# First expert layer of a four-layer network: one block of 64 units over four samples, the gate by Silu

### Which function is being tuned?

```python
def _L0_ffn_ref(x, gate_w, dense_1_w, dense_1_b, dense_2_w, dense_2_b):
    def swiglu(x):                                  # ALPHA = 1.702, LIMIT = 9.0
        g, v = (x[..., 0::2], x[..., 1::2])
        g = jnp.clip(g, None, LIMIT)
        v = jnp.clip(v, -LIMIT, LIMIT)
        return g * jax.nn.sigmoid(ALPHA * g) * (v + 1)
    xf = x.reshape(B * L, D)
    gate = xf @ gate_w
    weights, sel = jax.lax.top_k(gate, k=TOP_K)     # TOP_K = 2
    weights = jax.nn.softmax(weights, axis=-1)
    h = jnp.einsum('ecd,td->tec', dense_1_w, xf) + dense_1_b[None]
    h = swiglu(h)
    y = jnp.einsum('edf,tef->ted', dense_2_w, h) + dense_2_b[None]
    y_sel = jnp.take_along_axis(y, sel[:, :, None], axis=1)
    out = jnp.einsum('tkd,tk->td', y_sel, weights)
    return out.reshape(B, L, D)

x = x + jnp.tanh(g_ffn[0]) * _L0_ffn_ref(_layernorm(x, axis=-1), ...)
```

### Which lines change?

The two blocks become one with 64 units over four samples, which loads and splits the weights once. The first two samples' normalization, transposes and logits stay ahead of the units, in another order; those of the other two, their logits, choice and weights are put between units 7 and 29. Transposed rows of samples 2 and 3 go through the ring S. ScalarE computes Silu of 1.702 times the gate, which is 1.702 times the wanted product; GpSimd divides the second weights by 1.702 once and has no work in the units. The turned weights and three of the four samples' bias sums are copied out of PSUM by ScalarE; VectorE adds the first sample's biases after its fourth expert. VectorE's order in a unit is value clip, gate clip of unit `j + 2`, product, and then the weighted sum.

```diff
-    def __init__(self, b, name, src, ring):
-        self.b, self.core, self.name, self.src, self.ring = b, b.core, name, src, ring
+    def __init__(self, b, name, src, ring, later=None):
+        self.b, self.core, self.name, self.src = b, b.core, name, src
+        self.rings = [ring, ring, later or ring, later or ring]
         self.s_st = b.sem(name + "_st")
         self.s_mv = b.sem(name + "_mv")
...
+        mm.then_inc(self.rings[u].full, 1)

     def scalar_hi(self, a, u):
-        bank = self.ring.read(a, (self.name, u))
+        bank = self.rings[u].read(a, (self.name, u))
...
                                      t.stage[32 * m:32 * m + 32, part, u % 2, :]).then_inc(att.s_q[n % att.slots], 16)


-def block_experts0_half(core, h):
...
+def block_experts0(core):
+
+
+    core.half(None)
+    with ExitStack() as mem, Block(core, "e0") as b:
...
-        comb = sb("combine", [P, HALF * NT, E0])
+        comb = sb("combine", [P, PAIR * NT, E0])
-        norm = Norm(b, "norm", core.x, core.n)
-        turn = Turn(b, "turn", norm)
+        lead = Lead(b, "lead", core.x, b.D, b.S)
...
-        units = [(u, e, s) for u in range(HALF) for e in range(E0) for s in range(2)]
+        s_w2 = b.sem("w2")
+        units = [(u, e, s) for u in range(PAIR) for e in range(E0) for s in range(2)]
+        n_units = len(units)
         b1, _ = COL["b1"]
+        acc = lambda u: core.toks(core.x1, u)
...
-            turn.tensor(pe)
-            bank = b.S.fill(pe, "logits")
+            def logits(h):
+                bank = b.S.fill(pe, ("logits", h))
+                for u in range(HALF * h, HALF * h + HALF):
...
-            pe.wait_ge(s_comb, 1)
-            pe.wait_ge(s_ld[2], 32)
-            for u in range(HALF):
+            def turned_weights(u):
+                pe.wait_ge(s_comb, u // HALF + 1)
...
+            self_bank = [None]
+            lead.tensor(pe, 0)
+            lead.tensor(pe, 1)
+            lead.ready(pe, 0)
+            hidden(0)
+            hidden(1)
+            logits(0)
+            hidden(2)
+            pe.wait_ge(s_w2, 1)
+            for j in range(3, n_units + 3):
+                if j < n_units:
                     hidden(j)
-                if j == 3:
-                    second_biases(pe)
+                if j == 9:
+                    turned_weights(0)
+                    turned_weights(1)
+                if j in (11, 12):
+                    second_biases(j - 11)
+                if j in (13, 16):
+                    lead.tensor(pe, 2 + (j > 13))
+                if j == 19:
+                    logits(1)
+                if j in (25, 26):
+                    turned_weights(j - 23)
+                if j in (28, 29):
+                    second_biases(j - 26)
                 down(j - 3)
...
-            turn.scalar(a)
-            for c in range(E0 // 2):
...
+            def turned_weights(u):
...
+            def second_biases(u):
...
+            w_hi(0)
+            lead.scalar_hi(a, 0)
+            w_hi(1)
+            lead.scalar_hi(a, 1)
...
-                a.activation(sg[:, j % 4, :], gc[:, j % 4, :], ACT.Sigmoid, scale=1.702).then_inc(s_sg, 1)
+                a.activation(sg[:, j % 4, :], gc[:, j % 4, :], ACT.Silu, scale=1.702).then_inc(s_sg, 1)
                 bank = b.A.read(a, ("h", j))
                 a.activation(vc[:, j % 4, :], bank, ACT.Identity, bias=bv[:, e, s:s + 1]).then_inc(b.A.free, 1)
+                if j in (0, 2):
+                    w_hi(2 + j // 2)
+                if j == 1:
+                    weights01(0)
+                if j == 9:
+                    turned_weights(0)
+                    turned_weights(1)
+                if j == 13:
+                    b.S.done(a, ("bias", 0))
+                    second_biases(1)
+                if j in (13, 16):
+                    lead.scalar_hi(a, 2 + (j > 13))
+                if j == 20:
+                    weights01(1)
+                if j in (25, 26):
+                    turned_weights(j - 23)
+                if j in (28, 29):
+                    second_biases(j - 26)
...
-            for j, (u, e, s) in enumerate(units):
-                g.wait_ge(s_sg, j + 1)
-                g.tensor_tensor(sg[:, j % 4, :], sg[:, j % 4, :], gc[:, j % 4, :], ALU.mult).then_inc(s_t, 1)
+            lead.gpsimd(g, 0)
+            lead.gpsimd(g, 1)
+            w_lo(0)
+            w_lo(1)
+            g.wait_ge(s_ld[2], 32)
+            g.tensor_scalar(w2[:, :, :], w2[:, :, :], 1.0 / 1.702, None, ALU.mult).then_inc(s_w2, 1)
+            w_lo(2)
+            w_lo(3)
+            lead.gpsimd(g, 2)
+            lead.gpsimd(g, 3)
...
+            def combined(h):
...
+            def combine(u, e):
+                if e == 0:
+                    v.wait_ge(s_comb, u // HALF + 1)
+                bank = b.O.read(v, ("y", u, e))
+                if e:
+                    b.O.done(v, ("y", u, e - 1))
+                elif u:
+                    b.S.done(v, ("bias", u))
...
+            def late_biases():
...
+            def finish(u):
...
-            v.wait_ge(s_w01, 1)
...
-                    src = b.S.read(v, ("bias", u))
-                    ins = v.tensor_copy(acc[:, 0:NT, :], src.rearrange("p (t d) -> p t d", t=NT))
-                    ins.then_inc(b.S.free, 1)
...
-            for u in range(HALF):
-                bank = b.S.read(v, ("wt", u))
-                v.tensor_copy(wt[:, NT * u:NT * u + NT, :], bank[0:E0, :].rearrange("p (t d) -> p t d", t=NT))\
-                    .then_inc(b.S.free, 1)
-            n = len(units)
-            for j in range(n + 3):
-                if j >= 4 and units[j - 4][2]:
+            logits(0)
+            choose(0)
+            for j in range(n_units + 4):
+                if j < n_units:
+                    clip_value(j)
+                if j + 2 < n_units:
+                    clip(j + 2)
+                if j < n_units:
+                    hidden(j)
+                if j == 2:
+                    combined(0)
+                if 5 <= j and units[j - 4][2]:
                     combine(*units[j - 4][:2])
-                if j + 2 < n:
-                    clip(j + 2)
-                if j < n:
-                    b.A.done(v, ("h", j))
-                    v.tensor_scalar(vc[:, j % 4, :], vc[:, j % 4, :], -8.0, 10.0, ALU.max, ALU.min).then_inc(s_vc, 1)
-                    v.wait_ge(s_vc, j + 1)
-                    v.wait_ge(s_t, j + 1)
-                    if j >= 3:
-                        wait_y(v, j - 3)
-                    v.tensor_tensor(hid[:, j % 3, :], sg[:, j % 4, :], vc[:, j % 4, :], ALU.mult).then_inc(s_h, 1)
-            combine(*units[n - 1][:2])
+                if j == 11:
+                    late_biases()
+                if j >= 20 and j % 16 == 4:
+                    finish(j // 16 - 1)
+                if j in (7, 10):
+                    lead.vector_stats(v, 2 + (j > 7))
+                if j in (9, 12):
+                    lead.vector_apply(v, 2 + (j > 9))
+                if j in (14, 17):
+                    lead.vector_lo(v, 2 + (j > 14))
+                if j == 19:
+                    logits(1)
+                    choose(1)
+                if j == 22:
+                    combined(1)
+            finish(PAIR - 1)
...
```

More of the change, by code:

```diff
@@ L391, in tensor @@
         pe.wait_ge(self.s_n, u + 1)
-        bank = self.ring.fill(pe, (self.name, u))
+        bank = self.rings[u].fill(pe, (self.name, u))
         for i in range(NT):
             mm = pe.transpose(bank[:, i * P:(i + 1) * P], self.rows(u)[:, i, :], self.core.K("ident"))
-        mm.then_inc(self.ring.full, 1)
+        mm.then_inc(self.rings[u].full, 1)
     def scalar_hi(self, a, u):
-        bank = self.ring.read(a, (self.name, u))
+        bank = self.rings[u].read(a, (self.name, u))
         a.activation(self.core.nh4[:, u, :], bank, ACT.Copy).then_inc(self.s_hi, 1)
     def vector_lo(self, v, u):
-        bank = self.ring.read(v, (self.name, u))
+        bank = self.rings[u].read(v, (self.name, u))
         v.wait_ge(self.s_hi, u + 1)
         v.tensor_tensor(self.core.nl4[:, u, :], bank, f32(self.core.nh4[:, u, :]), ALU.subtract)\
-            .then_inc(self.ring.free, 1)
+            .then_inc(self.rings[u].free, 1)
     def ready(self, pe, u):
-        self.ring.done(pe, (self.name, u))
+        self.rings[u].done(pe, (self.name, u))
 class Attend:
@@ L1485, in _ @@
                                      t.stage[32 * m:32 * m + 32, part, u % 2, :]).then_inc(att.s_q[n % att.slots], 16)
-def block_experts0_half(core, h):
-    core.half(h)
-    with ExitStack() as mem, Block(core, "e0" + "ab"[h]) as b:
+def block_experts0(core):
+    core.half(None)
+    with ExitStack() as mem, Block(core, "e0") as b:
         sb = core.sb(mem, b.name + "_")
@@ L1503, in block_experts0_half @@
         gc = sb("gate_clipped", [P, 4, T])
-        sg = sb("gate_sigmoid", [P, 4, T])
+        sg = sb("gate_silu", [P, 4, T])
         vc = sb("value", [P, 4, T])
         hid = sb("hidden", [P, 3, T])
```

(161 more changed lines are left out.)

### What does the profiler show before the change?

One profiled execution on the slowest core, in us unless ns is written; L12 is line 12 of the kernel. 1 busy time (PEld: TensorE's weight loads), 2 busy tenths in 40 slices (PEclk: granted clock), 3 DMA queues, 4 the chain that ended last, 5 costly groups with the idle time before them and its releaser, 6 DMA issues. The chain is left out here.

```text
span 1587.7 us, 19461 instructions
## 1 busy us (share of the span) xinstructions
PE 1227.5 (77%) x6812; PEld 791.3 (50%) x6812; DVE 968.3 (61%) x2320; ACT 642.8 (40%) x1049; POOL 440.9 (28%) x345
## 2 busy tenths in 40 slices
PE   5786897895798888989865785497598977776984
PEld 4343676774344454544433544363466655554433
DVE  2763797896778759666534554564454543556644
ACT  1464442443266555555632352254322211332660
POOL 1222454552135425333432032215100000003112
PEclk9998797897699999998976678667878875776995
DMA  5211002001744243434001810470100000001100
GB/s 171 52 41 58 23 1 69 12 1 41 170 121 132 94 105 95 107 81 120 1 1 28 238 40 1 113 193 0 45 1 15 0 1 1 12 12 40 33 21 27
DMA packets 56655, 92.04 MB, mean 58 GB/s; under 512 B 14255, under 2 KB 19711, under 8 KB 56047
## 3 DMA queue, kind: packets, MB, share of 16 engines
q1 hardware_dynamic: 56559, 90.80, 21.2%
HBM read 56.03 MB, written 27.49 MB: 53 GB/s over the span
## 5 line engine op out<-in xcount | busy, mean ns | idle before, releaser
L2372 DVE TENSOR_REDUCE s_score_max<-banks 128x1 f32<-128x512 f32 x256 | 166.4, 685 | 83.7 <-PE banks L2031 83.1
L2227 ACT ACTIVATE s_weights<-banks 128x512 f32<-128x512 f32 x256 | 141.2, 595 | 128.5 <-PE banks L2049 128.0
L2031 PE MATMUL banks<-s_k_stack,s_q_stack 96*128 96x512 f32 x256 | 116.8, 467 | 38.8 <-DVE s_score_max L2372 21.5
L2328 POOL TENSOR_TENSOR s_masked<-s_weights,consts 128x512 f32<-128x512 f32 x64 | 82.1, 1282 | 231.0 <-ACT s_weights L2227 230.9
L286 POOL TENSOR_TENSOR rstd<-var_eps,consts 128x4 f32<-128x4 f32 (+1 forms) x30 | 29.4, 990 | 380.8 <-DVE var_eps L268 380.8
L2049 PE MATMUL banks<-s_q_stack,s_k_stack 104*128 104x512 f32 x256 | 116.8, 462 | 9.2 <-ACT s_weights L2227 4.2
L311 PE MATMUL banks<-consts,x_norm 128*128 128x128 f32 x112 | 29.5, 423 | 100.4 <-DVE x_norm L293 100.4
L2049 PEld LDWEIGHTS banks<-s_q_stack,s_k_stack 104*128 104x128 f32 x256 | 50.2, 198 | 82.1 <-ACT s_weights L2227 56.4
L2031 PEld LDWEIGHTS banks<-s_k_stack,s_q_stack 96*128 96x128 f32 x256 | 53.1, 208 | 68.3 <-DVE s_score_max L2372 40.6
L311 PEld LDWEIGHTS banks<-consts,x_norm 128*128 128x128 f32 x112 | 19.4, 211 | 112.8 <-DVE x_norm L293 110.0
L2054 PE MATMUL banks<-s_weights,consts 128*32 128x512 f32 x512 | 69.1, 612 | 0.3 <-ACT s_inv_sums L2234 0.3
(11 more groups left out here) (574 smaller groups left out, 3390.9 us busy)
## 6 DMA issues: line engine op xcount, KB each, us to landing
s_q_stack<-qk_scratch SPq DMA_DIRECT2D x48, 256.0 KB, 4.1
s_k_stack<-qk_scratch SPq DMA_DIRECT2D x48, 256.0 KB, 6.3
qk_scratch<-normT_hi SPq DMA_DIRECT2D x26, 256.0 KB, 2.0
qk_scratch<-normT_lo SPq DMA_DIRECT2D x26, 256.0 KB, 2.3
w1a_q_stack<-qk_scratch SPq DMA_DIRECT2D x24, 256.0 KB, 4.5
w1b_q_stack<-qk_scratch SPq DMA_DIRECT2D x24, 256.0 KB, 4.5
qk_scratch<-w1a_proj_parts SPq DMA_DIRECT2D x16, 256.0 KB, 5.9
qk_scratch<-w1b_proj_parts SPq DMA_DIRECT2D x16, 256.0 KB, 6.6
```

What stands on the lines that cost most here:

```text
L2031: pe.matmul(bank, qs[0:STK, n % 3, lane, t * P:t * P + P], ks[0:STK, n % 3, lane, :], start=True, stop=True)\
L2227: a.activation(weights(i)[:, lane, :], bank, ACT.Exp, scale=scale).then_inc(b.A.free, 1)
L2328: g.tensor_tensor(pm[:, i % 2, :, :], weights(i)[:, :, kt * P:(kt + 1) * P], core.K("mask").unsqueeze(1).to_broadcast([P, 4, P]), ALU.mult ...
L2372: v.tensor_reduce(mx[:, n % 2, t, lane:lane + 1], bank, AX, ALU.max).then_inc(b.D.free, 1)
```

### How fast was the old version?

| | |
|---|---|
| time, median of 3 runs | 1582.6 us (1582.47 to 1585.49) |
| profiled execution: time, span of the trace | 1589.32 us, 1587.7 us |
| granted TensorE clock, mean | 0.827 |
| PE busy | 1227.5 us (77%) |
| PEld busy | 791.3 us (50%) |
| DVE busy | 968.3 us (61%) |
| ACT busy | 642.8 us (40%) |
| POOL busy | 440.9 us (28%) |

### What was predicted before the run?

VectorE was taken to set the pace in the steady units. Gains of 8 + 13 + 4 + 4 = 29 us, less 2 us, gave 27 us and 1555.6 us; predicted 1555 us, range 1546 to 1566.

### What happened to the run time?

Run time went up by 1.0%.

The changed kernel takes 1598.64 us (median of 4 runs, 1596.06 to 1601.78), the kernel before 1582.53 us (median of 4, 1578.26 to 1585.49). The ratio is 1.0105, 95% interval 1.0074 to 1.0135: it is slower by about 16 us, where 27 us of gain were forecast.

A forecast was written before the change was run, and what follows sets the result against it.

The forecast's parts named there:

- VectorE sets the pace in the units: Steady units, 200 to 215 us: VectorE, not GpSimd, sets the pace, busy 14.39 of 15.00 us.
- taking GpSimd off makes a pair 0.24 us shorter: Units: without GpSimd's product a pair loses 0.24 us, so 64 units lose about 8 us.
- The value clip is held up by GpSimd: Units: the value clip takes 0.66 us in one unit of a pair, 0.42 in the other, through contention with GpSimd.
- The seam between the blocks: From 253 to 297 us, between the blocks: 44.0 us, VectorE busy for 31.05; one stream shortens it but does not remove it.
- 13 us idle: Seam between the blocks: VectorE's idle 13 us go with one stream.
- 4 us of copies and contention: Seam: copies moved to ScalarE, and small VectorE work no longer against GpSimd's weight split, give some 4 us.
- 4 us at the first head: First head: hidden units start before the logits and TensorE no longer waits 2.90 us for combine weights; 4 us gained.
- 2 us taken back for new stalls and table switches: Loss of 2 us: stalls around units 16 to 20, and Silu/Sigmoid table switches at 1.28 us each.
- The way to end slower: Units: if Silu and Identity share no ScalarE table, 64 units cost 83 us more, near 1638 us; chance of slower 0.04.

### Why was the prediction wrong?

The main cause of the measured outcome is the order of VectorE's queue, which the change altered together with all else. Before, VectorE began its pass over a unit with the weighted sum, and then clipped the gate two units ahead. Now that clip stands ahead of the product and the sum last. TensorE's next down projection needs the PSUM bank (a buffer for its products) that the sum frees, the matmuls of the next gate stand behind that projection, and the clip waits for them. With the clip ahead of the sum this is a closed ring, and a pair of units takes 6.62 us where it took 5.04: 1.58 us more in a steady pair, which over 32 pairs would make about 50 us. With the sum put back to the start of the pass, and all else of the change kept, a pair takes 4.56 us and the kernel 1545.5 us, against 1598.6 as changed and 1583.0 before. With the gate clip moved behind the sum instead, a pair takes 4.80 us and the kernel 1553.7. With the sum alone moved to the end in the old kernel, a pair takes 7.08 us and that kernel 1640.5 us (one run).

One count sorts all five kernels. In VectorE's queue the last gate clip ahead of the sum of a pair belongs to the fifth unit after that pair in the three kernels where a pair takes 5.04, 4.56 and 4.80 us, and to the sixth in the two where it takes 6.62 and 7.08. So the wrong order puts one more unit of TensorE and its clip into the ring, 2.28 us in the changed kernel's trace (from one clip to the next, 331.12 to 333.40). By an estimate from these numbers the ring without it takes 6.62 - 2.28 = 4.34 us, less than the 4.56 us that TensorE is busy with a pair when it has no gap.

Point by point:

- *VectorE sets the pace in the units, so taking GpSimd off makes a pair 0.24 us shorter.* This step failed. It priced VectorE's instructions and took their order as free. VectorE's busy time did fall, from 4.83 to 4.41 us a pair, and the pair grew by 1.58 us. In the diff the sum stands in another place of the loop; I read it as the same work. The size was off as well: with the sum first a pair is 0.48 us shorter, twice what I gave, and VectorE no longer sets the pace there; over 15 us in mid-stream TensorE is busy for 15.00 us and VectorE for 14.26.
- *The value clip is held up by GpSimd: 0.66 us in one unit of a pair, 0.42 in the other.* The traces bear it out as a size: all 64 clips of the changed kernel took 26.9 us, 0.42 us each, with GpSimd out of the units. In the trace before, the long clip, from 207.33 us, starts under a GpSimd product of 206.30 to 207.71 us, and the short one, from 205.41, under none. The page SBUF — State Buffer of the Trainium skill (section SBUF: two separate sides) says that VectorE and GpSimd share a pair of ports as an exclusive lock. The traces agree with that. It was not isolated by a run of its own.
- *The seam between the blocks, 13 us idle and 4 us of copies and contention, and 4 us at the first head.* The direction held, and the total was too small. With the sum at the start of the pass the expert block ends at 333.4 us, 42.1 us earlier than the 375.5 before; 32 pairs at 0.48 us less make 15.4 us of that, which leaves about 27 us for seam and head, net of what the change added elsewhere in the block, where I had 21 less 2. Of these terms the runs show only the head apart: in the changed kernel the first down projection starts at 168.5 us against 177.4, 8.9 us earlier where I had 4. Whether the 13 us of idle time went, and what the copies gave, stays open.
- *2 us taken back for new stalls and table switches.* The table loads were there, five of 1283 ns in the changed kernel's expert block; what they cost was not measured apart. Nor were the stalls: with the sum first, the kernel takes 73.3 us from the gate clip of unit 6 to that of unit 30, between which most of the work of samples 2 and 3 stands, where 12 pairs at 4.56 us would make 54.7. These 18.6 us hold that work itself and any stalls it causes, and the runs do not part them.
- *The way to end slower: Silu and Identity in different ScalarE tables, two loads per unit, near 1638 us.* It did not happen: 64 Silus met three loads in front of them, and two more stood before the Sigmoids of the router. The way that did happen was not among those I named.

The page on Perfetto Trace Analysis in the Trainium skill (section Optimization Strategy) says that a gap which repeats on the engine that ought to be full can mean too few buffers for the next tile. This case agrees in part: TensorE's gap of 1.78 us did end when a PSUM bank came free, yet with the same two banks the gap went when the order of another engine changed.

### What carries over to other kernels?

When a diff moves a call inside a software-pipelined loop, write out for each instruction of the moved engine what it waits for on the other engines and what waits for it, and look for a closed ring through the in-order queues, before adding up durations. Put what frees another engine's buffer ahead of what waits for that engine. A period in which two engines wait for one another and neither is full (4.84 and 4.41 of 6.62 us) is the mark of such a ring, and moving one call tells it from too much work.

### What did the runs show of the hardware?

A switch between Silu and Sigmoid on ScalarE took one table load of 1283 ns each way in the changed kernel, and Silu, Identity and Copy alternated without any. The times of a switch are seen in the timeline of the changed kernel:

```profile
166.99 0.19 ACT L1625 ACTIVATE e_weights<-e_logit_diff 128x8 f32<-128x8 f32 x1
...
167.20 1.28 ACT L1652 ACT_TABLE_LOAD   x1
...
168.49 0.63 ACT L1652 ACTIVATE e_gate_silu<-e_gate_clipped 128x512 f32<-128x512 f32 x1
```

The load starts 0.02 us after the last Sigmoid ends and the Silu 0.01 us after the load, so the whole switch took about 1.3 us. The page ScalarE: Activation LUTs of the Trainium skill (section What ACT_TABLE_LOAD costs) gives the same 1283 ns for the load and adds a drain of about 1380 ns; this timeline shows no such gap.

A VectorE instruction can be held up far beyond its own size by one on GpSimd. In the head of the changed kernel an addition over 16 columns took 2.33 us, from 153.59 to 155.92 us, while GpSimd ran the low part of the weight split until 155.89; in the kernel before the same addition took 0.17 us with GpSimd idle. Just ahead of it, a normalization of 128x128 took 2.46 us, from 151.21 us, under the first half of that split; the median of its kind in that kernel is 0.34 us.

```profile
151.24 4.65 POOL L1678 TENSOR_TENSOR e_w_lo<-e_w_raw,e_w_hi 128x1024 fp32r<-128x1024 f32 x2 [0.84 <-ACT e_w_hi L1629]
...
153.59 2.33 DVE L1762 TENSOR_SCALAR e_b_value<-cols 128x16 f32<-128x16 f32 x1
```
